# Block-major order for queries and relative logits in a halo-attention block followed by a recurrent layer

## The chip, the cores and the metric

The kernel runs on one core of a Trainium2 chip. The metric is device time in microseconds (us) of one execution, lower is better; the median of three runs before the change is 4328.86 us. Engine names as in the profile: PE is TensorE (matmul), PEld its weight load, DVE is VectorE, ACT is ScalarE, POOL is GpSimd, SP is SyncE.

## The reference

One layer with two halves. The first half is halo attention on an image of 8 x 256 x 64 x 64: channels are normalised, queries, keys and values are projected, and each 8 x 8 block of queries attends to the 14 x 14 window around it, with a bias made of a part that depends on the key's row and a part that depends on its column. The second half is a gated recurrence over the 4096 tokens of each image.

```python
x = x + _L0_conv_ref(_ln_c(x), ...)      # attention
t = _to_tokens(x)
t = t + _L0_ffn_ref(_ln_t(t), ...)       # recurrence

# inside the attention, 8 heads of 32:
rw = _rel_logits_1d(qq, width_rel)
rh = _rel_logits_1d(qq.transpose(0, 2, 1, 3), height_rel)
bias = rh.transpose(0, 2, 1, 3)[:, :, :, :, None] + rw[:, :, :, None, :]
attn = jnp.einsum('bnqd,bnkd->bnqk', q * SCALE, k) + _pos_bias(q, height_rel, width_rel)
attn = jnp.where(mask[None, :, None, :], jnp.finfo(attn.dtype).min, attn)
attn = jax.nn.softmax(attn, axis=-1)
out = jnp.einsum('bnqk,bnkd->bnqd', attn, v)

# inside the recurrence:
i_t = jax.nn.sigmoid(xi_t + h @ V_i)
g_t = jnp.tanh(xg_t + h @ V_c)
o_t = jax.nn.sigmoid(xo_t + h @ V_o)
c_new = h * c + i_t * g_t
h_new = o_t * jnp.tanh(c_new)
```

Everything is in 32-bit floats.

## The kernel before

The attention half walks over 64 rows of blocks: 8 images, 8 rows of blocks each. One row is a band of 8 image lines, 512 tokens, that is 8 blocks of 64 queries side by side; all eight heads are worked on. Each engine has its own hand-written program; they meet by semaphores only. On PE all 64 rows are written out, on ACT, DVE, POOL and SP the middle rows run in a loop. The second half, the recurrence, starts when all rows are done, and the change does not touch it.

A row has eight units, u = 0 to 7 (two neighbouring blocks and four heads each). PE's `slots` writes out a row: in slot u it transposes the probabilities of two units ago (`turn_probs`, L583), does one piece of other work, spreads the inverse sums (`spread_sums`, L594), makes the scores of unit u (`scores`, L569) and weighs the values of two units ago (`weigh_values`, L610). Between scores and the exponential stands a maximum on DVE (`largest`, L1036); ACT's `weigh` (L883) makes the exponentials. The pieces of other work belong to other rows, so that a row is prepared while its predecessors are computed: `relate` of the next row in slot 0, `keys` and `values` of the row after it in slots 1 to 4, `output` of the row before in slots 4 and 5, `queries` in slots 6 and 7 (`keys`, `queries` and `output` all go through `project`, L498), and means and inverses for the normalisations (`mean1` and `mean2`, L444).

The change lies along the path of the queries:

- `queries` (PE) leaves the projected queries of a row in PSUM, in the order of the image: image line r, block pair x, parity o, column c.
- `keep_queries` (ACT, L860) copies them to `q_b` in SBUF, 128 partitions by 256 elements, four copies a row. Before, `q_b` has the order parity, line, column, block (o, r, c, x), so that four blocks stand side by side.
- `relate` (PE) multiplies them with the relative tables `rely` (by line, L545) and `relx` (by column, L549). Four tiles of 64 x 64 of the array take turns: two halves of the head channels times two parities of blocks. One matmul has 64 columns: all queries with one line (L545) or one column (L549), over two groups of heads and four blocks. The results add up in two PSUM banks that have the order of `q_b` without parity.
- `place_queries` (ACT, L873) copies the queries of one head, 32 partitions by 512 elements, from `q_b` into `q_a`, where each block has its 64 queries side by side. Eight copies a row.
- `place_relative` (DVE, L1027) adds the mask to the relative logits and writes them into `q_a` under the queries, 32 partitions by 512 elements, eight operations a row: one in unit 0, four in unit 1, three in unit 2. `scores` then gets scores and bias from one matmul.

Each fp32 matmul of the program is recorded as two MATMUL and two LDWEIGHTS instructions, so the 32 matmuls of L545 and the 32 of L549 of a row are 64 records each in the trace. `relate` waits for `q_evac` (after `keep_queries`); after it, `mean1`, `keys(ahead, 1)` and the scores of the next row wait for `r_evac`, which `place_relative` raises. `q_a`, `q_b` exist twice, for even and odd rows.

Of the kernel before, what the change touches and what calls it, by code (L numbers as in the profile page):

```python
# [27 lines left out]
ACT = mybir.ActivationFunctionType  # L28
# [6 lines left out]
G = C // P  # L35
HEADS = 8
D = 32
HPG = HEADS // G
BLK, HALO = 8, 3
WIN = BLK + 2 * HALO  # L40
NB = WW // BLK
ROWS = B * NB
Q = BLK * BLK
# [32 lines left out]
def metaformer(nc, x, wq, wk, wv, wo, b_out, rel_y, rel_x, U, V, bias, ident_d, mean_d, onehot_d, mask_d, out):  # L76
    ctx = ExitStack()
    with ctx:
# [17 lines left out]
        def carve(*shape):  # L96
            n = 1
            for s in shape:
                n *= s
            v = arena[:, at[0]:at[0] + n]  # L100
            at[0] += n
            assert at[0] <= arena.shape[1], at[0]
            if len(shape) == 1:
                return v
            names = "abcde"[:len(shape)]
            return v.rearrange(f"p ({' '.join(names)}) -> p {' '.join(names)}", **dict(zip(names, shape)))

        def carve_row():

            return carve(PAIRS, NB, P), carve(PAIRS * SPAN + WW), carve(NB, 2, C)
# [5 lines left out]
        odd = carve_row()  # L118
# [3 lines left out]
        rely = carve(BLK, P // 2)  # L122
        relx = carve(2, BLK, P // 2)
# [5 lines left out]
        q_b = [carve(G, BAND) for _ in range(2)]  # L129
# [33 lines left out]
        ps = ctx.enter_context(nc.psum_tensor("ps", [P, 8, 512], F32))  # L163
        S_BANK, PT_BANK, O_BANK, STAT_BANK = 0, 2, 4, 5
        MISC_A, MISC_B = 6, 7
# [50 lines left out]
        def count(n, per, more=0):  # L216

            return n[0] * (2 * per) + (n[1] * per + more)
# [8 lines left out]
        def await_(eng, s, value, last=None):  # L227

            if isinstance(value, int):
                value = value if last is None else min(value, last)  # L230
                if value <= 0:
                    return
            eng.wait_ge(s, value)
# [205 lines left out]
        def _(pe):  # L439
            mm = nc.tensor.matmul  # L440
# [93 lines left out]
            def relate(n):  # L534

                pe.wait_ge(q_evac, count(n, 2, 2))
                await_(pe, xn_ready, count(n, 1, 2), ROWS)
                await_(pe, tn_ready, count(n, 1, -3))
                qv = q_b[n[1] % 2].rearrange("p g (o r c x) -> p g o r c x", o=2, r=BLK, c=BLK)
                tiles = [(slice(Q * pair, Q * pair + Q), slice(Q * odd, Q * odd + Q), odd,  # L540
                          ps[:, (MISC_A, STAT_BANK)[pair], :].rearrange("p (g r c x) -> p g r c x", g=G, r=BLK, c=BLK))
                         for pair, odd in ((0, 0), (1, 1), (0, 1), (1, 0))]
                for y in range(BLK):
                    for dims, to, odd, rv in tiles:
                        mm(rv[to, :, y, :, :], rely[dims, y, :], qv[dims, :, odd, y, :, :], start=(y == 0), stop=False,  # L545
                           skip_group_check=True)
                for c in range(BLK):
                    for dims, to, odd, rv in tiles:
                        last = mm(rv[to, :, :, c, :], relx[dims, odd, c, :], qv[dims, :, odd, :, c, :], start=False,  # L549
                                  stop=(c == BLK - 1), skip_group_check=True)  # L550
                last.then_inc(r_ready, 1)

# [95 lines left out]
            def slots(n):  # L648
# [3 lines left out]
                if exists(after):  # L652
                    relate(after)
# [86 lines left out]
            spread1((0, 1))  # L740
            pe.wait_ge(consts, 16 * 10)
            relate((0, 0))
            keys((0, 1), 0)
            keys((0, 1), 1)
# [95 lines left out]
        def _(act):  # L840
            copy = nc.scalar.activation
# [12 lines left out]
            def keep_queries(n, m):  # L854

                await_(act, r_ready, count(n, 1, -1))
                await_(act, qa_ready, count(n, HEADS, -HEADS))
                act.wait_ge(q_ready, count(n, 2, m + 1))
                for odd in range(2):
                    last = copy(q_b[n[1] % 2][:, m, Q * 4 * odd:Q * 4 * odd + Q * 4].rearrange("p (r c x) -> p r c x", r=BLK, c=BLK),  # L860
                                ps[:, (MISC_B, MISC_A)[m], :].rearrange("p (r x o c) -> p o r c x", r=BLK, o=2, c=BLK)[:, odd],
                                ACT.Copy)
                last.then_inc(q_evac, 1)

            def place_queries(n, h):

                if h == 0:
                    act.wait_ge(q_evac, count(n, 2, 2))
                    await_(act, s_ready, count(n, UNITS, -UNITS))
                pair, hl = divmod(h, 2)  # L870
                g, lo = h // HPG, D * (h % HPG)
                dst = q_a[n[1] % 2][2 * D * hl:2 * D * hl + D, pair, :, Q * hl:Q * hl + Q]
                copy(dst.rearrange("p (x o) q -> p o x q", o=2),  # L873
                     q_b[n[1] % 2][lo:lo + D, g, :].rearrange("p (o q x) -> p o x q", q=Q, o=2), ACT.Copy)\
                    .then_inc(qa_ready, 1)

            def weigh(n, u):
# [21 lines left out]
            def step(n):  # L899
                before, after, ahead = row(n, -1), row(n, 1), row(n, 2)  # L900
                for u in range(UNITS):
                    if u >= 2:
                        keep_turned(n, u - 2)
                    elif exists(before):
                        keep_turned(before, u + UNITS - 2)
                    if exists(ahead):
                        if u == 2:
                            keep_keys(ahead, 1)
                        if u in (3, 4):
                            keep_values(ahead, u - 3)  # L910
                    if exists(after):
                        place_queries(after, u)
                    if exists(ahead):
                        if u == 1:
                            keep_keys(ahead, 0)
                        if u in (6, 7):
                            keep_queries(ahead, u - 6)
                    if u == 1 and exists(before):
                        keep_wide(before, DUOS - 1)
                    if u in (3, 5, 7):  # L920
                        keep_wide(n, (u - 3) // 2)
                    weigh(n, u)
# [3 lines left out]
            keep_values((0, 0), 0)  # L926
            keep_values((0, 0), 1)
            keep_queries((0, 0), 0)
            keep_queries((0, 0), 1)
            act.wait_ge(cleared, 3)  # L930
            keep_keys((0, 1), 0)
            place_queries((0, 0), 0)
            place_queries((0, 0), 1)
            keep_keys((0, 1), 1)
            place_queries((0, 0), 2)
# [42 lines left out]
        def _(dve):  # L978
# [38 lines left out]
            def place_relative(n, jobs):  # L1017

                if jobs[0] == 0:
                    dve.wait_ge(r_ready, count(n, 1, 1))  # L1020
                    await_(dve, s_ready, count(n, UNITS, -UNITS))
                to_all = q_a[n[1] % 2].rearrange("p (g a) x q -> p g a x q", g=G)
                for job in jobs:
                    a, hl, odd = job // 4, job // 2 % 2, job % 2
                    lo, to = Q * odd + D * hl, D * (2 * hl + 1)
                    far = mask[lo:lo + D, bass.ds(count(n, 1), 1), odd::2]
                    tt(to_all[to:to + D, :, a, odd::2, Q * hl:Q * hl + Q],  # L1027
                       ps[lo:lo + D, (MISC_A, STAT_BANK)[a], :].rearrange("p (g q x) -> p g x q", g=G, x=NB // 2),
                       far.unsqueeze(3).to_broadcast([D, G, NB // 2, Q]), ALU.add).then_inc(r_evac, 1)

            def largest(n, u):
# [32 lines left out]
            def step(n):  # L1064
                before, past, after, far = row(n, -1), row(n, -2), row(n, 1), row(n, 3)
                for u in range(UNITS):
                    if u == 0 and exists(before):
                        keep_result(before, 2)
                    if u == 1 and exists(after):
                        place_relative(after, range(1, 4))  # L1070
                    if u == 2:
                        if exists(after):
                            place_relative(after, range(5, 8))
                        if exists(before):
                            keep_result(before, 3)
# [16 lines left out]
                    if u in (0, 1) and exists(after):  # L1092
                        place_relative(after, range(4 * u, 4 * u + 1))
# [379 lines left out]
```

## Time and profile before

| | us |
|---|---|
| median of three runs | 4328.86 (4324.22 to 4331.85) |
| the profiled execution, its own time | 4327.29 |
| its span in the trace | 4325.4 |
| PE busy | 4146.9 (96%) |
| ACT busy | 2747.9 (64%) |
| DVE busy | 2373.2 (55%) |
| POOL busy | 1182.7 (27%) |

The profiled execution lies within the three runs; about 2 us of its time lie outside the span. The attention half takes the first 2.7 ms or so, the recurrence the rest. A group of instructions has its busy time, the mean duration of one, and the idle time that stood ahead of them with what ended it. "issue" means that the engine waited for nothing that the profile shows. Durations of matmuls overlap, since they are pipelined: how long a run of matmuls takes is read from where it starts to where the next starts.

### The profile page before, as it was taken

The page shows a single profiled execution, that of the slowest core. Times are in us where ns is not written, and L with a number is a line of the kernel's source. Part 1 is how long each engine was busy: PE and PEld are TensorE (multiplying, and loading weights), DVE is VectorE, ACT ScalarE, POOL GpSimd, SP SyncE. Part 2 cuts the span into 40 slices and gives each one's busy share as a digit, 9 for nine tenths or more (in the row PEclk, how much of TensorE's full clock was granted, in tenths as well). Part 3 has the DMA queues.
Part 4 walks back from the last instruction along what each step waited for, and adds up shares of the span by engine and source line. Part 5 has one row for each costly group of instructions (what it writes and reads, how often), then busy time and mean ns, then how long its engine had stood idle before and what let it go on. Part 6 is the DMA issues. An engine that isn't in the chain of part 4 may idle for free. (4 is left out here: it accounts for less than half of the span.)

```text
span 4325.4 us, 149851 instructions
## 1 busy us (share of the span) xinstructions
PE 4146.9 (96%) x56768; PEld 3173.9 (73%) x56768; DVE 2373.2 (55%) x4057; ACT 2747.9 (64%) x8055; POOL 1182.7 (27%) x1165
## 2 busy tenths in 40 slices
PE   7999999999999999999999997999999999999998
PEld 4666666666666666666666664999999999999997
DVE  4666666666666666666666665333333333333433
ACT  4777777777777777777777775444444444444443
POOL 2323323323233233233232322001222222222221
PEclk9999999999999999999999998999999999999999
DMA  4455555555555555555555555201022022022000
GB/s 151 134 140 137 144 140 135 150 132 143 139 138 142 141 138 147 139 136 147 139 138 140 138 139 144 117 0 78 19 97 116 0 116 116 0 116 102 15 39 40
DMA packets 737159, 485.15 MB, mean 112 GB/s; under 512 B 548842, under 2 KB 682730, under 8 KB 733164
## 3 DMA queue, kind: packets, MB, share of 16 engines
q1 hardware_dynamic: 736748, 478.67, 39.9%
q8 instruction: 380, 6.23, 0.6%
q14 instruction: 31, 0.25, 0.0%
HBM read 310.00 MB, written 168.57 MB: 111 GB/s over the span
## 5 line engine op out<-in xcount | busy, mean ns | idle before, releaser
L961 ACT ACTIVATE arena<-ps,gate_bias 128x128 f32<-128x128 f32 x1824 | 570.8, 364 | 864.9 <-PE ps L796 864.9
L883 ACT ACTIVATE arena<-ps,arena 128x196 f32<-128x196 f32 x2048 | 841.4, 423 | 379.1 <-PE ps L583 281.7
L796 PEld LDWEIGHTS ps<-arena 128*128 128x128 f32 x7296 | 862.3, 192 | 18.1 <-DVE arena L1182 1.8
L796 PE MATMUL ps<-arena 128*128 128x128 f32 x7296 | 863.8, 275 | 1.9 <-DVE arena L1182 1.6
L787 PE MATMUL ps<-arena 128*128 128x256 f32 x3648 | 840.1, 380 | 4.0 <-issue 4.0
L498 PE MATMUL ps<-arena 128*128 128x512 f32 x1536 | 764.2, 617 | 14.7 <-DVE arena L1027 11.4
L1036 DVE TENSOR_REDUCE arena<-ps 128x4 f32<-128x784 f32 x512 | 498.9, 974 | 462.1 <-PE ps L569 456.6
L787 PEld LDWEIGHTS ps<-arena 128*128 128x128 f32 x3648 | 671.7, 191 | 83.5 <-issue 4.4
L1281 POOL COPY arena<-arena 128x128 f32<-128x128 f32 x512 | 150.4, 294 | 1696.9 <-DVE arena L1042 1692.7
L1174 DVE TENSOR_TENSOR arena<-arena 128x256 f32<-128x256 f32 x304 | 129.3, 425 | 836.1 <-ACT arena L961 836.1
L873 ACT ACTIVATE arena<-arena 32x512 f32<-32x512 f32 x512 | 577.6, 1128 | 9.4
L569 PE MATMUL ps<-arena 64*64 64x196 f32 x8192 | 462.0, 338 | 16.7 <-ACT arena L883 10.8
L498 PEld LDWEIGHTS ps<-arena 128*128 128x128 f32 x1536 | 268.5, 193 | 239.4 <-issue 220.4
L569 PEld LDWEIGHTS ps<-arena 64*64 64x64 f32 x8192 | 267.9, 132 | 232.3 <-issue 206.7
L1339 POOL TENSOR_TENSOR arena<-arena 128x1024 f32<-128x1024 f32 x64 | 190.2, 2972 | 873.7 <-DVE arena L1182 873.7
L883 ACT ACTIVATION_READ_ACCUMULATOR arena<-ps,arena 128x1 f32 x2048 | 415.0, 203 | 0.0
L1027 DVE TENSOR_TENSOR arena<-ps,arena 32x512 f32<-32x512 f32 x512 | 352.1, 688 | 75.1 <-PE ps L549 60.9
L610 PEld LDWEIGHTS ps<-arena 98*32 98x32 f32 x16384 | 254.7, 110 | 163.2 <-issue 157.7
L1048 DVE COPY arena<-ps 98x512 f32<-98x512 f32 x512 | 349.9, 683 | 19.6 <-PE ps L583 17.5
L610 PE MATMUL ps<-arena 98*32 98x64 f32 x16384 | 339.8, 222 | 14.8 <-issue 9.6
L583 PE MATMUL ps<-arena 64*98 64x64 f32 x8192 | 340.6, 223 | 7.3 <-issue 6.4
L890 ACT ACTIVATE arena<-ps 98x512 f32<-98x512 f32 x512 | 310.7, 607 | 5.0 <-PE ps L583 5.0
(73 smaller groups left out, 4286.5 us busy)
## 6 DMA issues: line engine op xcount, KB each, us to landing
arena<-v_scratch SPq DMA_DIRECT2D x1024, 98.0 KB
arena<-in_x SPq DMA_DIRECT2D x128, 512.0 KB, 4.5
arena<-k_scratch SPq DMA_DIRECT2D x256, 225.5 KB, 3.9
arena<-tn_scratch SPq DMA_DIRECT2D x9, 4096.0 KB, 21.4
k_scratch<-arena SPq DMA_DIRECT2D x64, 512.0 KB, 4.6
v_scratch<-arena SPq DMA_DIRECT2D x64, 512.0 KB, 4.5
t_scratch<-arena SPq DMA_DIRECT2D x256, 128.0 KB, 4.3
tn_scratch<-arena SPq DMA_DIRECT2D x256, 128.0 KB, 4.2
```

Source lines behind the costliest of these rows:

```text
L498: last = mm(ps[:, bank, :], w[:, kt, m * P:(m + 1) * P], rhs(kt), start=(kt == 0), stop=(kt == G - 1), skip_group_check=True)
L569: last = mm(ps[Q * par:Q * par + Q, S_BANK + hl, 256 * a:256 * a + KEYS], q_a[n[1] % 2][dims, pair, i, Q * hl:Q * hl + Q], keys_of(k_line[ ...
L583: last = nc.tensor.transpose(ps[0:KH, PT_BANK + par, lo:lo + Q], probs[u % BUFS][rows, s, KH * kh:KH * kh + KH], ident[rows, rows])
L610: last = mm(ps[D * j:D * j + D, O_BANK, lo:lo + Q], v_t[n[1] % 2][0:KH, 2 * duo + par, kh, D * h:D * h + D], p_t[u % 2][0:KH, par, kh, slo ...
L787: mm(dst[:, m], w_u[:, k, kt, P * m:P * m + P], src[:, kt], start=(m == 0 and kt == 0), stop=False, skip_group_check=True)
L796: last = mm(ps[:, 3 * (r // 2 % 2) + k, lo:lo + COLS], w_h[:, k, kt, P * m:P * m + P], prev[:, kt, :], start=False, stop=(m == G - 1 and k ...
L873: copy(dst.rearrange("p (x o) q -> p o x q", o=2), q_b[n[1] % 2][lo:lo + D, g, :].rearrange("p (o q x) -> p o x q", q=Q, o=2), ACT.Copy)\
L883: last = copy(probs[u % BUFS][:, s, :], ps[:, S_BANK + s // 2, 256 * (s % 2):256 * (s % 2) + KEYS], ACT.Exp, bias=nmx[u % BUFS][:, s:s + 1 ...
L961: last = nc.scalar.activation(gate[k][:, COLS * m:COLS * m + COLS], ps[:, 3 * (r // 2 % 2) + k, COLS * (G * (r % 2) + m):COLS * (G * (r % ...
L1027: tt(to_all[to:to + D, :, a, odd::2, Q * hl:Q * hl + Q], ps[lo:lo + D, (MISC_A, STAT_BANK)[a], :].rearrange("p (g q x) -> p g x q", g=G, x ...
L1036: nc.vector.tensor_reduce(nmx[u % BUFS], s, AX_X, ALU.max, negate=True).then_inc(mx_ready, 1)
L1048: cp(p_t[u % 2][0:KH, 1].rearrange("p h l q -> p (h l q)"), ps[0:KH, PT_BANK + 1, :]).then_inc(pt1_evac, 1)
```

## The change

`q_b` and the relative logits in PSUM get the order parity, block, line, column (o, x, r, c), so that the 64 queries of a block stand side by side from `keep_queries` on. Nothing else moves: the same instructions are issued in the same order on every engine, with the same numbers of elements. What differs is the pattern in which elements are read and written: `keep_queries` reads runs of eight from PSUM instead of single elements, `place_queries` and `place_relative` read runs of 64 instead of every fourth element, `relate` by line (L545) reads and writes runs of eight instead of runs of 32, and `relate` by column (L549) reads and writes single elements, eight apart, instead of runs of four.

```diff
-                qv = q_b[n[1] % 2].rearrange("p g (o r c x) -> p g o r c x", o=2, r=BLK, c=BLK)
+                qv = q_b[n[1] % 2].rearrange("p g (o x r c) -> p g o x r c", o=2, r=BLK, c=BLK)
                 tiles = [(slice(Q * pair, Q * pair + Q), slice(Q * odd, Q * odd + Q), odd,
-                          ps[:, (MISC_A, STAT_BANK)[pair], :].rearrange("p (g r c x) -> p g r c x", g=G, r=BLK, c=BLK))
+                          ps[:, (MISC_A, STAT_BANK)[pair], :].rearrange("p (g x r c) -> p g x r c", g=G, r=BLK, c=BLK))
                          for pair, odd in ((0, 0), (1, 1), (0, 1), (1, 0))]
                 for y in range(BLK):
                     for dims, to, odd, rv in tiles:
-                        mm(rv[to, :, y, :, :], rely[dims, y, :], qv[dims, :, odd, y, :, :], start=(y == 0), stop=False,
+                        mm(rv[to, :, :, y, :], rely[dims, y, :], qv[dims, :, odd, :, y, :], start=(y == 0), stop=False,
                            skip_group_check=True)
                 for c in range(BLK):
                     for dims, to, odd, rv in tiles:
-                        last = mm(rv[to, :, :, c, :], relx[dims, odd, c, :], qv[dims, :, odd, :, c, :], start=False,
+                        last = mm(rv[to, :, :, :, c], relx[dims, odd, c, :], qv[dims, :, odd, :, :, c], start=False,
                                   stop=(c == BLK - 1), skip_group_check=True)
...
-                    last = copy(q_b[n[1] % 2][:, m, Q * 4 * odd:Q * 4 * odd + Q * 4].rearrange("p (r c x) -> p r c x", r=BLK, c=BLK),
-                                ps[:, (MISC_B, MISC_A)[m], :].rearrange("p (r x o c) -> p o r c x", r=BLK, o=2, c=BLK)[:, odd],
+                    last = copy(q_b[n[1] % 2][:, m, Q * 4 * odd:Q * 4 * odd + Q * 4].rearrange("p (x r c) -> p x r c", r=BLK, c=BLK),
+                                ps[:, (MISC_B, MISC_A)[m], :].rearrange("p (r x o c) -> p o x r c", r=BLK, o=2, c=BLK)[:, odd],
...
-                     q_b[n[1] % 2][lo:lo + D, g, :].rearrange("p (o q x) -> p o x q", q=Q, o=2), ACT.Copy)\
+                     q_b[n[1] % 2][lo:lo + D, g, :].rearrange("p (o x q) -> p o x q", q=Q, o=2), ACT.Copy)\
...
-                       ps[lo:lo + D, (MISC_A, STAT_BANK)[a], :].rearrange("p (g q x) -> p g x q", g=G, x=NB // 2),
+                       ps[lo:lo + D, (MISC_A, STAT_BANK)[a], :].rearrange("p (g x q) -> p g x q", g=G, x=NB // 2),
```

On PE, in slot 0 of the first row, where `relate` of the next row stands between the transposes (L583) and the spreading of the sums (L594); the numbers are partitions x columns of the output's pattern, and the count that of matmuls in the program:

```order
 L610 MATMUL ps<-arena 32x64 x16
 L583 MATMUL ps<-arena 98x64 x16
-L545 MATMUL ps<-arena 64x2x32 x32
-L549 MATMUL ps<-arena 64x16x4 x32
+L545 MATMUL ps<-arena 64x8x8 x32
+L549 MATMUL ps<-arena 64x64 x32
 L594 MATMUL ps<-arena 128x128
 L569 MATMUL ps<-arena 64x196 x8
```

No instruction changed its place: the two runs of 32 matmuls keep it, and only their patterns differ, 8 runs of 8 in place of 2 runs of 32 and 64 single elements in place of 16 runs of 4. ACT's and DVE's rows are the same in both.

## Rows read from the trace of the kernel before

**Rows 1.** The page: its head, and the queue that brings instructions.
```profile
span 4325.4 us, 149851 instructions
...
q8 instruction: 380, 6.23, 0.6%
```

**Rows 2.** Stretch of 60 rows: length; PE, PEld, DVE, ACT, POOL busy; clock; DMA.
```profile
140.00:2600.00 2460.00, 2362.38 (x42969) 1550.43 (x42966) 1645.66 (x2639) 1874.30 (x5523) 779.04 (x955) 0.99 0.56 140
```

**Rows 3.** What PE waited for in that stretch: us in total, times, longest.
```profile
PE ps L549 <- issue: 24.6, 27, 1.7
...
PE ps L444 <- DVE arena L1027: 15.6, 59, 0.3
PE ps L610 <- issue: 9.6, 13, 1.4
PE ps L498 <- DVE arena L1027: 8.5, 33, 0.3
PE ps L545 <- issue: 6.8, 10, 1.1
PE ps L583 <- issue: 6.4, 9, 1.1
PE ps L569 <- issue: 2.6, 5, 0.8
PE ps L569 <- ACT arena L873: 1.3, 2, 1.1
...
PE ps L498 <- issue: 0.8, 2, 0.6
```

**Rows 4.** Groups by line and shape: count, busy us, mean ns of one, idle before.
```profile
L873 ACT ACTIVATE arena<-arena 32x512 f32<-32x512 f32 x512 | 577.6, 1128 | 9.4
L1027 DVE TENSOR_TENSOR arena<-ps,arena 32x512 f32<-32x512 f32 x512 | 352.1, 688 | 75.1 <-PE ps L549 60.9
L1048 DVE COPY arena<-ps 98x512 f32<-98x512 f32 x512 | 349.9, 683 | 19.6 <-PE ps L583 17.5 <-issue 0.2
L890 ACT ACTIVATE arena<-ps 98x512 f32<-98x512 f32 x512 | 310.7, 607 | 5.0 <-PE ps L583 5.0
L897 ACT ACTIVATE arena<-ps 128x256 f32<-128x256 f32 x256 | 98.7, 386 | 229.9 <-PE ps L610 229.5
L860 ACT ACTIVATE arena<-ps 128x256 f32<-128x256 f32 x256 | 82.3, 371 | 12.3 <-PE ps L498 10.8
L549 PE MATMUL ps<-arena 64*64 64x64 f32 x4096 | 80.7, 219 | 26.1 <-issue 26.0
```

**Rows 5.** Timeline of PE around one `relate`: start, us, line, count, idle before.
```profile
1291.44 1.16 PE L545 MATMUL ps<-arena 64*64 64x64 f32 x64
1292.42 1.11 PE L549 MATMUL ps<-arena 64*64 64x64 f32 x64
1293.46 0.33 PE L594 MATMUL ps<-arena 128*128 128x128 f32 x1
```

**Rows 6.** Timeline of PE: four waits inside L549, each six rows after the last.
```profile
470.57 0.93 PE L549 MATMUL ps<-arena 64*64 64x64 f32 x48 [0.37 <-issue]
...
716.54 0.92 PE L549 MATMUL ps<-arena 64*64 64x64 f32 x44 [0.28 <-issue]
...
962.87 0.81 PE L549 MATMUL ps<-arena 64*64 64x64 f32 x40 [0.81 <-issue]
...
1210.35 0.80 PE L549 MATMUL ps<-arena 64*64 64x64 f32 x36 [0.66 <-issue]
```

**Rows 7.** Timeline of PE: one `output` and one `queries`, each with its successor.
```profile
1229.97 1.88 PE L498 MATMUL ps<-arena 128*128 128x512 f32 x4
1231.68 0.27 PE L594 MATMUL ps<-arena 128*128 128x128 f32 x1
...
1240.48 1.88 PE L498 MATMUL ps<-arena 128*128 128x512 f32 x4
1242.20 0.27 PE L594 MATMUL ps<-arena 128*128 128x128 f32 x1
```

## The prediction

> **What bounds the kernel now.** First the stretch in which the attention half runs steadily, 60 of its 64 rows [rows 2]: of 2460 us PE is busy for 2362, ACT for 1874, DVE for 1646, and the granted clock is 0.99, all but always the upper of its two levels, 2.4 GHz. One row takes 2460 / 60 = 41.0 us, and PE has 97.6 us without work in all of it, 1.6 us a row. So PE sets the pace, and what the change can give to the other engines counts only as far as PE now waits for them. Second, what PE waits for [rows 3]: for ACT's `place_queries` (L873) 1.3 us in the whole stretch, for DVE's `place_relative` (L1027) 15.6 + 8.5 = 24.1 us, and nearly half, 24.6 + 9.6 + 6.8 + 6.4 + 2.6 = 50 us, is "issue", of which most falls into `relate` or just behind it. Third, the groups [rows 4]: the copy that the change means to help is by far the dearest of its size, 1128 ns for 512 elements, where another copy of 512 elements on ACT takes 607. Fourth, `relate` itself [rows 5]: its 64 records by line start 0.98 us before those by column, and these take 1.04 us until the next matmul starts.
>
> **The issue waits** need a reading of their own, since they decide what a slower `relate` costs. They stand at fixed places of the program, not of time: in rows that lie six apart, the wait falls with 48, 44, 40 and 36 records of L549 left [rows 6], always four fewer. The instruction queue carried 380 packets and 6.23 MB [rows 1], 16.4 KB each, so instructions come in blocks of one size. My reading is that PE runs through the small matmuls of `relate` faster than the next block arrives, and waits at the block's edge. That the large matmuls of L498 have only 0.8 us of it [rows 3] speaks for that. If so, a `relate` that takes longer shortens these waits: time that the column loop loses ahead of the edge is taken off the wait behind it.
>
> **ACT.** `place_queries` reads every fourth element now and runs of 64 after. Taking the 607 ns of a copy with runs on both sides [rows 4], each of the 512 copies gains 521 ns, 4.2 us a row and 267 us of ACT's busy time. On PE's path of this lie the 1.3 us [rows 3]; I take −1 us for the whole kernel. At the start, the eight copies of the first row come once with nothing ahead of them to hide behind: at most 8 x 0.52 = 4.2 us more, which I don't take but keep in the range. `keep_queries` costs nothing: it already reads single elements from PSUM, at 371 ns, against 386 ns for a copy of equal size with runs [rows 4], so its runs of eight can gain as little. What hides all of ACT's work is PE; were PE to become shorter by 486 us over the stretch (2362 − 1874), ACT's 267 would begin to count.
>
> **DVE.** `place_relative` reads PSUM in steps of four elements at 688 ns; a copy of 512 elements that reads PSUM in a run takes 683 [rows 4]. So the gain is 5 ns each, 0.04 us a row, at most 2.6 us in all where PE waits for it. I take 0.
>
> **PE, by line (L545).** Runs of 32 become runs of eight. `output` reads its operand in runs of eight already and takes 1.71 us for four records; `queries`, which reads one long run, takes 1.72 [rows 7]. Reading in runs of eight is free. Writing in them is not in the trace, but the column loop writes runs of four at 1.04 us against 0.98 for the line loop with 32 [rows 5]: at most 0.06 x 64 = 4 us, and I take 0.
>
> **PE, by column (L549): the term that decides.** Runs of four become single elements, 32 bytes apart, read from SBUF and written to PSUM, which no matmul here does now. The lower bound is 0: with runs of four these matmuls cost no more than with runs of 32, but for the 0.06 us. The upper bounds come from the nearest row that reads single elements from SBUF, the copy L873: 521 ns more for 512 elements is 1.02 ns for each. A row has 64 records of 64 columns in four tiles. If the four tiles pay side by side, as they now run, that is 16 x 64 x 1.02 ns = 1.04 us a row, which doubles the loop, and 64 x 1.04 = 67 us in all. If two tiles that read the same partitions share the penalty's bottleneck, it is 2.08 us a row and 133 us; if all four follow each other, 4.18 us and 267 us. I take 1.04 us: copy and matmul take a fresh element from SBUF about equally fast when they read runs (`queries` takes 1.72 us for 4 x 512 columns [rows 7], 0.84 ns for each; ACT's copies of 512 and 256 elements differ by 607 − 386 = 221 ns [rows 4], 0.86 ns for each), so the same delay per element should show. This delay is told of ACT, and PE's reader may be another: that is the first rival.
>
> The Trainium skill has a rule on this, in "Advanced Engine Details and Errata", sections SBUF Cachelines and PSUM Cachelines: reads want at least two hits on a 16-byte line, and matmuls slow down significantly when two consecutive elements in PSUM are not side by side. It speaks against this change and for a slower column loop; the row of L873 agrees with its first half, and no run here shows the second. The "Vector Engine (DVE) Microarchitecture Reference", section Measured stream behaviour on trn2, has 1.73 ns for hops at every element against 1.05; an estimate with that difference in place of 1.02 would make the end 4346 us.
>
> **The sum.** The column loop adds 67 us. Against it stand the issue waits of the stretch. Those behind `relate` (L569, L583, L610) come to 18.6 us in 27 waits [rows 3], 0.69 us each, most of them shorter than 1.04 us: 18 us go. Those inside L549 come to 24.6 us in 27 waits; ahead of each lies a part of the loop, (64 − records left) / 64, and for each I take the smaller of the wait and that part of 1.04 us. The first has 52 records left and 0.2 us to give, the last 16 and 0.8; together 13 us go. Those in L545 stay, since the slower loop comes after them. 67 − 18 − 13 − 1 = +35 us. The profiled execution took 4327.3 us itself, 1.6 below the median of its runs, which is within their spread. Forecast: **4362 us**, 0.8% slower. Its own range: half the delay gives 33 − 13 − 7 = +13 (4340), and the full delay with no wait shortened +67 (4394).
>
> Nothing else moves: all other waits of PE on DVE and back (24.1 us) follow the matmuls that release them and shift as a whole, and the recurrence is not touched. No wait is added, so nothing queues up behind one.
>
> **Rivals.**
> 1. *PE does not mind single elements.* PE's reader is not ACT's, and one that works ahead may hide the delay; that a change of run every four elements costs nothing now allows it. Then the change is invisible: −1 us from ACT, up to −4 more at the start, 4322 to 4327 us. The same holds if up to a third of the delay comes through: 64 x 0.35 = 22, less 14 of waits, +8 us. It would also be the end if `place_queries` were slow for another reason than its steps (32 partitions, or the shift between partitions) and the change didn't shorten it: 4327 us. L1027 also works on 32 partitions and shifts them, without such a price, which speaks against that.
> 2. *The tiles pay one after another.* At 2.08 us a row, +133 less 21 and 19 of waits: 4420 us. At 4.18, +267 less 42: 4552 us. For it: two tiles at a time read the same 64 partitions with different columns. Against: they do so now, and four records take 0.98 / 16 = 61 ns, close to the 54 ns that 64 columns take at 0.84.
> 3. *Faster.* PE waits for `place_relative` 24.1 us in the stretch, at `mean1` and at `keys`, some 0.26 us each time and behind three operations of DVE. If a run of 64 lets each finish 0.09 us sooner (below 600 ns), both waits are gone and the end is 4327 − 24 − 1 = 4302 us. At 0.03 us each, 8 us, the gain begins to be measurable. Against it stands the 683 ns of the copy that reads a run [rows 4], and it needs rival 1 as well.
>
> **How the numbers follow.** The forecast, a column loop about twice as long, gets 0.44; the shared or serial price 0.19 (0.13 for two tiles, 0.06 for four); no price that shows 0.31; faster 0.06. A measurement of this kernel can tell some 0.2%, 8.7 us, from no change. So slower by more has 0.44 + 0.19 = 0.63, within it 0.31, faster by more 0.06. The likeliest case gives 4362. The range goes from 4322, rival 1 with its gain at the start, to 4425, two tiles sharing; outside lie the four serial tiles (0.06), the faster case (0.06) and some of the spread around 4420, about 0.15.
>
> **What would show it.** ACT's L873 near 610 ns says that the copy's price was its steps; near 1128, that it wasn't. L860, L1027 and L545 should stay within some 20 ns or 0.06 us of what they are. The time from the first record of L549 to the matmul behind it decides all: 1.04 us now, 2.1 by the forecast, 3.1 or 5.2 by rival 2, unchanged by rival 1. The issue waits inside and behind L549 should fall from 43 us to about 12, those in L545 stay; if they don't fall, my reading of them is wrong and the end lies nearer 4394. A shorter row with unchanged matmuls would prove the whole reading wrong, that PE sets the pace.

## The result, and the profile after

| | before | after |
|---|---|---|
| median, us | 4324.22 (5 runs, 4321.63 to 4331.85) | 4350.32 (5 runs, 4346.31 to 4354.08) |
| ratio, 95% interval | | 1.0057 [1.0042, 1.0071] |
| span of the profiled execution, us | 4325.4 | 4348.5 |
| ACT busy, us | 2747.9 | 2491.9 |
| line loop of `relate` (L545), us a row | 0.98 | 0.98 |
| column loop of `relate` (L549), us a row | 1.04 | 2.01 |

The change makes the kernel slower by 0.6%, some 25 us, though it takes 256 us of work off ACT. The head of the page after it, and the groups of `place_relative` and of the copy that the change was made for:

```profile
span 4348.5 us, 149851 instructions
...
PE 4197.8 (97%) x56768; PEld 3218.7 (74%) x56768; DVE 2372.9 (55%) x4057; ACT 2491.9 (57%) x8055; POOL 1180.6 (27%) x1165
...
L1027 DVE TENSOR_TENSOR arena<-ps,arena 32x512 f32<-32x512 f32 x512 | 352.1, 688 | 126.6 <-PE ps L549 112.5
...
L873 ACT ACTIVATE arena<-arena 32x512 f32<-32x512 f32 x512 | 319.1, 623 | 9.4
```

L873 fell from 1128 to 623 ns [rows 4]: the copy was slow because of its steps. L1027 stayed at 688 ns, so reading PSUM in steps of four elements had cost DVE nothing. DVE only waits longer for `relate` now: 112.5 us instead of 60.9.

The timeline of PE around one `relate` without a wait, to be held against [rows 5] (start, length, line, count):

```profile
2049.14 1.16 PE L545 MATMUL ps<-arena 64*64 64x64 f32 x64
2050.12 2.07 PE L549 MATMUL ps<-arena 64*64 64x64 f32 x64
2052.12 0.33 PE L594 MATMUL ps<-arena 128*128 128x128 f32 x1
```

The line loop still starts 0.98 us ahead of the column loop; the column loop now takes 2.00 us here until the next matmul starts, 2.01 in the median row. What PE waited for, from 140 to 2620 us (total, times, longest):

```profile
...
PE ps L444 <- DVE arena L1027: 15.5, 59, 0.3
PE ps L498 <- DVE arena L1027: 12.3, 47, 0.3
PE ps L549 <- issue: 11.0, 19, 0.9
PE ps L545 <- issue: 9.1, 10, 1.4
PE ps L583 <- issue: 1.3, 1, 1.3
...
PE ps L569 <- issue: 0.5, 2, 0.3
PE ps L610 <- issue: 0.3, 1, 0.3
PE ps L594 <- issue: 0.3, 1, 0.3
```

Against [rows 3] the issue waits behind `relate` (L569, L583, L610) have all but gone, 18.6 to 2.1 us, those inside L549 fell from 24.6 to 11.0, those in L545 grew from 6.8 to 9.1. The attention half ends where the recurrence begins; up to there PE's busy time is, before and after (length, PE busy, PEld busy, DVE, ACT, POOL, clock, DMA):

```profile
0.00:2699.00 2699.00, 2541.65 (x45825) 1664.21 (x45825) 1772.74 (x2830) 2002.84 (x5890) 833.16 (x1026) 0.99 0.55 141
```

```profile
0.00:2722.00 2722.00, 2592.56 (x45824) 1708.06 (x45824) 1772.71 (x2830) 1748.60 (x5890) 831.68 (x1026) 0.99 0.55 139
```

PE has 50.9 us more of work and 157.4 − 129.4 = 28 us less without work: 23 us, the whole difference of the spans. The recurrence takes as long as before.

The two executions did not have quite the same clock. From 140 to 2600 us, PE's granted clock fell to the lower of its two levels, 1.2 GHz, eight times for 3.4 us before the change and four times after it; PE was at work for 63% or more of the 4 us ahead of each fall. Around the fall at 1280.6 us of the kernel before, a piece of a row that one row earlier took 3.15 us (1239.05 to 1242.20) took 4.42 (1280.42 to 1284.84), 1.27 more. Four such falls are an estimated 5 us, so at one clock the traces would lie some 28 us apart. The measured ratio says 25 (18 to 31).

### The profile page after: what moved, and what is told of

Read it like the earlier page. It is cut to its first block and busy times, and to the rows that moved or that the text cites. A ratio compares the mean times of both kernels' runs of the same rounds, so it can differ in the third digit from the quotient of the medians.

```text
span 4348.5 us, 149851 instructions
## 1 busy us (share of the span) xinstructions
PE 4197.8 (97%) x56768; PEld 3218.7 (74%) x56768; DVE 2372.9 (55%) x4057; ACT 2491.9 (57%) x8055; POOL 1180.6 (27%) x1165
## 5 line engine op out<-in xcount | busy, mean ns | idle before, releaser
L498 PE MATMUL ps<-arena 128*128 128x512 f32 x1536 | 763.4, 614 | 18.5 <-DVE arena L1027 15.2
L1174 DVE TENSOR_TENSOR arena<-arena 128x256 f32<-128x256 f32 x304 | 129.4, 426 | 836.3 <-ACT arena L961 836.3
L569 PE MATMUL ps<-arena 64*64 64x196 f32 x8192 | 459.4, 339 | 9.3 <-ACT arena L883 8.9
L498 PEld LDWEIGHTS ps<-arena 128*128 128x128 f32 x1536 | 264.2, 192 | 246.3 <-issue 228.0
L569 PEld LDWEIGHTS ps<-arena 64*64 64x64 f32 x8192 | 264.8, 132 | 222.6 <-issue 195.1
L1027 DVE TENSOR_TENSOR arena<-ps,arena 32x512 f32<-32x512 f32 x512 | 352.1, 688 | 126.6 <-PE ps L549 112.5
L610 PEld LDWEIGHTS ps<-arena 98*32 98x32 f32 x16384 | 254.2, 110 | 153.9 <-issue 146.0
L610 PE MATMUL ps<-arena 98*32 98x64 f32 x16384 | 337.2, 223 | 7.6 <-DMA arena<-v_scratch 4.4
L583 PE MATMUL ps<-arena 64*98 64x64 f32 x8192 | 338.8, 223 | 1.8 <-issue 1.3
L873 ACT ACTIVATE arena<-arena 32x512 f32<-32x512 f32 x512 | 319.1, 623 | 9.4
```

The costliest lines, as they stand in the source:

```text
L498: last = mm(ps[:, bank, :], w[:, kt, m * P:(m + 1) * P], rhs(kt), start=(kt == 0), stop=(kt == G - 1), skip_group_check=True)
L569: last = mm(ps[Q * par:Q * par + Q, S_BANK + hl, 256 * a:256 * a + KEYS], q_a[n[1] % 2][dims, pair, i, Q * hl:Q * hl + Q], keys_of(k_line[ ...
L583: last = nc.tensor.transpose(ps[0:KH, PT_BANK + par, lo:lo + Q], probs[u % BUFS][rows, s, KH * kh:KH * kh + KH], ident[rows, rows])
L610: last = mm(ps[D * j:D * j + D, O_BANK, lo:lo + Q], v_t[n[1] % 2][0:KH, 2 * duo + par, kh, D * h:D * h + D], p_t[u % 2][0:KH, par, kh, slo ...
L873: copy(dst.rearrange("p (x o) q -> p o x q", o=2), q_b[n[1] % 2][lo:lo + D, g, :].rearrange("p (o x q) -> p o x q", q=Q, o=2), ACT.Copy)\
L1027: tt(to_all[to:to + D, :, a, odd::2, Q * hl:Q * hl + Q], ps[lo:lo + D, (MISC_A, STAT_BANK)[a], :].rearrange("p (g x q) -> p g x q", g=G, x ...
```

## The experiments

All ratios are to the kernel before, run beside each kernel on the same chip. The two loops are given by what they do, since "columns first" exchanges their lines; each is the median over the rows in which it has no wait. "Issue" is the sum of those waits on PE in the attention half, with their number.

| kernel | ratio, 95% interval | `place_queries`, ns | line loop, us | column loop, us | issue, us |
|---|---|---|---|---|---|
| before | 1 | 1128 | 0.98 | 1.04 | 52.2 (68) |
| changed | 1.0057 [1.0042, 1.0071] | 623 | 0.98 | 2.01 | 22.9 (36) |
| read singles by column | 1.0068 [1.0051, 1.0085] | 623 | 0.98 | 2.08 | 18.5 (28) |
| read singles by line | 1.0023 [1.0013, 1.0032] | 1129 | 1.87 | 1.08 | 14.7 (32) |
| pairs | 1.0004 [0.9993, 1.0014] | 663 | 0.98 | 1.06 | 51.6 (68) |
| copy alone | 1.0003 [0.9991, 1.0015] | 623 | 0.98 | 1.04 | 52.6 (66) |
| columns first | 1.0027 [1.0016, 1.0037] | 624 | 1.06 | 1.92 | 14.3 (28) |
| split | 1.0255 [1.0239, 1.0271] | 1128 | split | split | 6.3 (10) |
| split, pairs | 1.0269 [1.025, 1.0288] | 662 | split | split | 8.4 (12) |

### Reading or writing?

The changed column loop both reads and writes single elements. Two kernels part them: each keeps one of the two orders of before.

```diff
 # against the changed kernel: queries block-major, logits in PSUM as before
-mm(rv[to, :, :, y, :], rely[dims, y, :], qv[dims, :, odd, :, y, :], ...
+mm(rv[to, :, y, :, :].rearrange("p g c x -> p g x c"), rely[dims, y, :], qv[dims, :, odd, :, y, :], ...
-mm(rv[to, :, :, :, c], relx[dims, odd, c, :], qv[dims, :, odd, :, :, c], ...
+mm(rv[to, :, :, c, :], relx[dims, odd, c, :], qv[dims, :, odd, :, :, c].rearrange("p g x r -> p g r x"), ...
 ...
```

> Queries in block, position order as in the changed kernel; the relative logits in PSUM keep position, block order. So the column loop (L549) reads single elements from SBUF but writes runs of four, and the line loop (L545) reads runs of eight but writes single elements to PSUM, 16 bytes apart. My theory, a delay for each single element read from SBUF: L549 about 2.0 us a row, L545 0.98 as before, ACT's copy L873 about 620 ns, time about that of the changed kernel (ratio 1.005). Rival, the price lies in writing single elements to PSUM: L549 1.04 us, L545 about 2.0 us. If both cost, both lines take about 2.0 us and the time is some 80 us above before (ratio about 1.018).

Measured: L549, which reads singles and writes runs of four, takes 2.08 us; L545, which writes singles, 0.98. One `relate` of this kernel:

```profile
1304.19 1.16 PE L545 MATMUL ps<-arena 64*64 64x64 f32 x64
1305.17 2.15 PE L549 MATMUL ps<-arena 64*64 64x64 f32 x64
1307.25 0.33 PE L594 MATMUL ps<-arena 128*128 128x128 f32 x1
```

```diff
 # against the kernel before: queries as before, logits in PSUM block-major
-mm(rv[to, :, y, :, :], rely[dims, y, :], qv[dims, :, odd, y, :, :], ...
+mm(rv[to, :, :, y, :], rely[dims, y, :], qv[dims, :, odd, y, :, :].rearrange("p g c x -> p g x c"), ...
-mm(rv[to, :, :, c, :], relx[dims, odd, c, :], qv[dims, :, odd, :, c, :], ...
+mm(rv[to, :, :, :, c].rearrange("p g x r -> p g r x"), relx[dims, odd, c, :], qv[dims, :, odd, :, c, :], ...
 ...
```

> The counterpart: queries in position, block order as before, relative logits in PSUM in block, position order. The column loop (L549) reads runs of four and writes single elements to PSUM; the line loop (L545) reads single elements from SBUF, 16 bytes apart, and writes runs of eight. ACT's copy L873 stays at 1128 ns. Theory of the read delay: L545 about 2.0 us a row, L549 1.04 us, ratio about 1.005. Rival of the PSUM writes: L545 0.98 us, L549 about 2.0 us. Both: some 80 us above before.

Measured: now L545, which reads singles, is the slow one, and L549, which writes singles, is within 0.04 us as quick as before:

```profile
1334.94 2.07 PE L545 MATMUL ps<-arena 64*64 64x64 f32 x64
1336.81 1.13 PE L549 MATMUL ps<-arena 64*64 64x64 f32 x64
1337.88 0.33 PE L594 MATMUL ps<-arena 128*128 128x128 f32 x1
```

So the price follows the reading, in either loop, and the writing of single elements costs at most 0.04 us a row. The rival of the PSUM writes has fallen. The time was a surprise: a slow reading of nearly the same size (0.89 us a row instead of 0.97), ahead of the other loop instead of behind it, costs 10 us and not 25.

### Are runs of two enough?

Third order: block, position, head group, so that elements of the two head groups stand side by side. Every pattern in `relate` gets runs of at least two, `place_queries` and `place_relative` read every second element.

```diff
 # against the kernel before
-qv = q_b[n[1] % 2].rearrange("p g (o r c x) -> p g o r c x", o=2, r=BLK, c=BLK)
+qv = q_b[n[1] % 2].rearrange("p h t -> p (h t)").rearrange("p (o x r c g) -> p o x r c g", o=2, r=BLK, c=BLK, g=G)
-ps[:, (MISC_A, STAT_BANK)[pair], :].rearrange("p (g r c x) -> p g r c x", g=G, r=BLK, c=BLK))
+ps[:, (MISC_A, STAT_BANK)[pair], :].rearrange("p (x r c g) -> p x r c g", g=G, r=BLK, c=BLK))
 ...
```

> A third order, block, position, head group: the two groups of heads stand side by side, so the column loop reads and writes runs of two, the line loop runs of 16, and the copies of ACT and DVE read every second element. If a delay is paid for each run, L549 takes about 1.5 us and L873 about 870 ns, and the time is some 12 us above before. If runs of two are enough, as the Trainium skill's page Advanced Engine Details and Errata has it in SBUF Cachelines and PSUM Cachelines, L549 takes 1.04 us, L873 about 620 ns, and the time is that of before less at most 5 us (ratio 0.999 to 1.000), since PE does not wait for ACT.

Measured: L549 1.06 us, L873 663 ns, and no difference in time that can be told:

```profile
1329.26 1.16 PE L545 MATMUL ps<-arena 64*64 64x64 f32 x64
1330.24 1.12 PE L549 MATMUL ps<-arena 64*64 64x64 f32 x64
1331.30 0.33 PE L594 MATMUL ps<-arena 128*128 128x128 f32 x1
...
L873 ACT ACTIVATE arena<-arena 32x512 f32<-32x512 f32 x512 | 339.5, 663 | 9.4
```

Runs of two are enough for the matmul, and for the copy a step of two elements is nearly as good as a run. This order takes 228 of the change's 256 us off ACT (2519.4 us busy) and has none of its price on PE, and still it gains nothing.

### The copy alone

The kernel before, in which only the source of `place_queries` is read as if it were in block order. It leaves out that each query reaches its own place: its scores belong to other queries, the work is the same.

```diff
-     q_b[n[1] % 2][lo:lo + D, g, :].rearrange("p (o q x) -> p o x q", q=Q, o=2), ACT.Copy)\
+     q_b[n[1] % 2][lo:lo + D, g, :].rearrange("p (o x q) -> p o x q", q=Q, o=2), ACT.Copy)\
```

> The kernel before, with place_queries alone reading runs of 64 (its queries land in another order, so the scores belong to other queries). This is what the cheaper copy is worth by itself. My reading: L873 falls to about 620 ns, ACT's busy time by some 260 us, the time by 0 to 5 us (ratio 0.999 to 1.000), L545 and L549 unchanged. Rival, ACT sets the pace somewhere: a gain over 10 us.

Measured: ACT's busy time falls from 2747.9 to 2492.8 us, and the time doesn't fall: ratio 1.0003, its interval from −4 to +6 us. Within what this measurement can see, all that the copy lost had been hidden behind PE.

### What the issue waits are

Eight small matmuls more at the start of the kernel before:

```diff
             pe.wait_ge(norm_consts, 16 * 2)
+            for i in range(8):
+                mm(ps[:, S_BANK, 0:64], mean_w, ident[:, 0:64], start=True, stop=True)
             normalise((0, 0))
```

> The kernel before with eight small matmuls more at the start of PE's program (16 weight loads and 16 matmul records, 32 instructions, while PE waits for the first input). If the issue waits stand at the edges of instruction blocks, each edge now falls 32 instructions earlier in the work, so that a wait inside L549 leaves 16 records more to run: 64, 60, 56, 52 where it was 48, 44, 40, 36, and 42 where it was 26. If the waits belong to the work itself or to the time, the numbers stay. The time says nothing here.

Measured, in the rows that answer to those of before (the same rows of blocks, a few us later):

```profile
473.29 1.16 PE L549 MATMUL ps<-arena 64*64 64x64 f32 x64 [0.60 <-issue]
...
514.51 0.85 PE L549 MATMUL ps<-arena 64*64 64x64 f32 x42 [0.54 <-issue]
...
718.95 1.15 PE L549 MATMUL ps<-arena 64*64 64x64 f32 x60 [0.73 <-issue]
...
965.42 1.04 PE L549 MATMUL ps<-arena 64*64 64x64 f32 x56 [0.49 <-issue]
...
1213.22 1.03 PE L549 MATMUL ps<-arena 64*64 64x64 f32 x52 [0.93 <-issue]
```

64, 60, 56, 52 records are left where 48, 44, 40, 36 were [rows 6], and 42 where 26 were: exactly the 16 that were forecast. The waits stand at edges in the stream of instructions.

That they end when a block of instructions arrives can be read from the trace of before. The instruction queue q8 brings 350 packets of 16384 bytes between 140 and 2600 us, in which PE runs 89525 instructions, its sequencer's included: 256 a packet. If all of PE's instructions in the trace are counted through in groups of 256, 65 of the 66 waits of this stretch fall on two neighbouring places of the group, the 66th three places on. And the packets can be placed in time by narrow windows. This is the one ahead of the wait of 1.24 us that ends at 1252.00, in the window from 1249.40 to 1249.60 us:

```profile
q8 instruction: 1, 0.02, 38.3%
```

It starts in this window and takes 38.3% of 16 x 0.2 us, 1.23 us, so it has landed at about 1250.74, 1.26 us before PE goes on. All 66 waits end 1.20 to 1.85 us after the end of a q8 packet (median 1.42); only 9% of all moments of the stretch lie so. In the changed kernel its 34 waits end 1.20 to 1.94 us after one. So PE waits there for its next 256 instructions. Why a block comes too late is not shown.

### The same delay at another place

The changed kernel with the two loops of `relate` in the other order:

```diff
-                for y in range(BLK):
-                    ...
-                for c in range(BLK):
-                    ...
+                for c in range(BLK):
+                    ...      # start=(c == 0)
+                for y in range(BLK):
+                    ...      # stop=(y == BLK - 1)
```

> The changed kernel with the slow column loop ahead of the line loop in relate. The matmuls take as long as in the changed kernel (2.0 and 0.98 us a row). If the delay is partly paid out of issue waits behind it, more of them lie behind it now, as where the line loop was the slow one: waits of about 15 us are left instead of 23, and the time is about 10 us above before (ratio 1.002 to 1.004) instead of 25. If position does not matter: ratio 1.0057 again.

Measured: the loops nearly as expected, with L545 now the line of the column loop, 14.3 us of issue waits left, ratio 1.0027, 12 us:

```profile
1336.00 2.11 PE L545 MATMUL ps<-arena 64*64 64x64 f32 x64
1337.92 1.13 PE L549 MATMUL ps<-arena 64*64 64x64 f32 x64
1338.98 0.33 PE L594 MATMUL ps<-arena 128*128 128x128 f32 x1
```

So the same matmuls with the same delay cost half as much where more of the waits come behind them. The first surprise was of this kind too.

### Taking the waits away

The kernel before, with the first key projection of slot 1 moved between the two loops:

```diff
+                if between is not None:
+                    keys(between, 0)
                 for c in range(BLK):
                     for dims, to, odd, rv in tiles:
...
-                    relate(after)
+                    relate(after, ahead if exists(ahead) else None)
...
-                    keys(ahead, 0)
                     keys(ahead, 1, range(0, 1))
```

> The kernel before with the first key projection of slot 1 (four large records, 1.7 us) moved between the line loop and the column loop of relate. Nothing is computed otherwise. If the issue waits come from PE running through 256 small instructions faster than the next block arrives, 1.7 us of large matmuls in their midst shorten those behind the line loop, so the waits fall from 52 us to about 25 and the time by 15 to 25 us (ratio 0.994 to 0.997). Rivals: the waits only move into slot 1, or scores of unit 1 then wait for ACT's exponentials, whose lead there is 1.7 us: no gain, or a loss of up to 20 us.

Measured: the issue waits fell further than expected, to 6 us, and the time rose by 110 us. The waits of PE from 140 to 2600 us (in this kernel L498 is still `project`, L1028 is `place_relative`):

```profile
PE ps L498 <- DVE arena L1028: 125.6, 58, 2.2
PE ps L456 <- POOL arena L1276: 17.2, 55, 0.3
PE ps L444 <- DVE arena L1028: 7.4, 29, 0.3
PE ps L545 <- issue: 5.4, 7, 1.4
PE ps L498 <- issue: 0.4, 1, 0.4
PE ps L571 <- issue: 0.2, 1, 0.2
```

The second key projection, which stays in slot 1, waits for `place_relative`. That wait had been 0.26 us because the first projection stood ahead of it; without that cover it is 2.2 us in each row. My expectation named two rivals and neither was this one: not ACT, but DVE's three additions of unit 1. The waits explain 117 − 46 − 8 = 63 us, less the ends of some 58 waits that are gone. With them the granted clock fell, to 0.977 on the mean of the five runs against 0.991 before: in the steady stretch it went to its lower level 33 times instead of eight. Among 29 runs of the kernel before, one with a clock lower by 0.001 takes 3 us longer, which would make it 40 us or so. That is some 90 to 105 us of the 110; the rest stays open.

> The order block, position, head group of the pairs experiment together with the key projection between the two loops. ACT is half a microsecond a unit quicker here, so if it is ACT that spoils the split alone, this one is faster than the split by 5 to 20 us; if ACT never matters, the two are equal within 5 us.

The split with the pairs order came to 1.0269, with 123.1 us of the same wait. A quicker ACT doesn't help here either. No version was found that beats the kernel before.

## Why the prediction was right or wrong

The forecast was 4362 us, 35 above the profiled execution; 4350 was measured, 25 above before by the ratio. Direction, mechanism and place were right; several terms of the sum had another size, and one wait that it held constant grew.

- **PE sets the pace, ACT is hidden: shown.** The copy alone takes 255 us off ACT and nothing off the time. I had −1 us.
- **The copy's price was its steps: shown**, 1128 to 623 ns, forecast "near 610".
- **DVE's 0 and the line loop's 0: shown**, 688 ns and 0.98 us as before.
- **The column loop:** forecast "1.04 us a row" more, measured 0.97, 62 us in all instead of 67. Per element it is 0.97 us / 1024 = 0.95 ns, where the copy lost (1128 − 623) / 512 = 0.99 ns. The choice among the bounds, four tiles that pay side by side, was right; the serial rival and the rival without a price fell. That PE would lose per element what ACT loses was carried over from another engine: it came out, but nothing before the result had shown it. The prediction left open whether reading or writing would do it; the runs showed reading alone. The Trainium skill, "Advanced Engine Details and Errata", has both: by SBUF Cachelines reads want two hits on a line, and here the trace agrees, singles cost and runs of two do not. By PSUM Cachelines, a section of the same page of the Trainium skill, a pattern in PSUM without two elements side by side slows matmuls significantly; here, with 32-bit floats, it didn't: 0.98 and 1.08 us with single elements written against 0.98 and 1.04 in runs. The measurement decides.
- **The issue waits shrink: shown**, 50.8 to 22.5 us in the steady stretch where 31 us less was forecast, and by the two kernels in which the same or nearly the same delay, put ahead, costs half. Those inside L549 and behind it come to 13.1 us, forecast "about 12"; those in L545, which the prediction left as they were, grew by 2.3 us.
- **The term that was mis-sized is what a wait costs.** The sum took the idle time of a wait as its whole price. The trace of before has it otherwise:

```profile
1249.78 0.98 PE L549 MATMUL ps<-arena 64*64 64x64 f32 x50
1252.00 0.46 PE L549 MATMUL ps<-arena 64*64 64x64 f32 x14 [1.24 <-issue]
1252.38 0.33 PE L594 MATMUL ps<-arena 128*128 128x128 f32 x1
```

The loop takes 1252.38 − 1249.78 = 2.60 us here, 1.56 more than the 1.04 of [rows 5], though the idle time is 1.24. The rest, 0.32, is the end of the last matmul ahead of the wait and the start of the first behind it, which otherwise overlap and here count as busy: the two pieces last 0.98 and 0.46 us, a loop without a wait 1.11 in one piece. It is no single case: in the 31 loops of the steady stretch that have one such wait, all their records and the clock at its upper level, the loop is longer than its median by the idle time and 0.07 to 0.32 us more, 0.28 on the mean. With 32 waits fewer (66 to 34 in the steady stretch) that is 10 us more that were given back.

- **A wait that I had held constant grew:** L498 behind `place_relative`, 8.5 to 12.3 us, 33 to 47 times. The prediction let all waits on DVE shift as a whole; this one did not.

With these sizes the sum is 62 − 28 − 10 + 4 − 1 = +27 us, against 25 measured (18 to 31). For the kernel that reads singles by line it is 57 + 2 − 37.5 − 36 x 0.3 + 3 = +14, measured 10 (6 to 14); for the columns first 61 − 38 − 40 x 0.3 + 2 − 1 = +12, measured 12 (7 to 16); for the kernel that reads singles by column 66 − 34 − 40 x 0.3 + 4 − 1 = +23, measured 29 (22 to 37). In each sum the last term with a plus is what L498 waits more, and −1 is ACT's where its copy is quick. The 14 waits more of L498 in the changed kernel have such ends too, some 4 us that the sum leaves out, so the closeness is worth 5 us or so and no more.

## What to carry to other kernels

A layout has a reader and a writer on each side of a copy: making the copy's runs long took the runs away from the matmul behind it, and the matmul was on the engine that sets the pace. Before an engine's work is made cheaper, read what the bounding engine waits for; here it waited 1.3 us for ACT in 2460, and 255 us less of ACT's work were worth nothing that could be measured. And where a bounding engine has waits of its own, a delay ahead of them is partly free and a cover taken from ahead of another wait is dear.

## What the runs showed that I had not expected

- PE waits for its own instructions in and behind the small matmuls: 0.2 to 2 us, about one a row, at edges 256 instructions apart that move with the count of instructions, and, before and after the change, until 1.2 to 1.9 us after a packet of the instruction queue. They are 1.2% of the time of the kernel before. Each costs some 0.3 us more than the idle time that the profile gives it.
- Single 32-bit elements written to PSUM cost these matmuls nothing beyond 0.04 us a loop, single elements read from SBUF about 0.95 ns each, whether 16 bytes apart (1.87 us for the loop), 32 (1.92 to 2.01 us) or 256 (2.08 us).
- An experiment that took 46 us of waits away made the kernel 110 us slower, in large part since the work that it moved had been covering a wait of 2 us in every row.
